# Storing the last row group as two 64-row transfers from two queues in an 8-core masked-attention and layer-norm kernel

**Trace summary.** The page is one execution under the profiler, slowest core; times in us unless marked ns, Lnnn a source line. Parts: engine busy times, 40 slices in busy tenths (PEclk is TensorE's granted clock), DMA queues, the critical chain, the costliest instruction groups (busy, mean ns, idle before and its releaser), DMA issues.

```text
span 229.0 us, 2557 instructions; the slowest of 8 cores (227.8 to 229.0 us)
## 1 busy us (share of the span) xinstructions
PE 222.6 (97%) x994; PEld 184.4 (80%) x994; DVE 193.5 (85%) x214; ACT 118.7 (52%) x135; POOL 20.4 (9%) x16
## 2 busy tenths in 40 slices
PE   8799999999999999999999999999999999999992
PEld 7588888888888888888888888888888888888881
DVE  3589989797099999998899999999999999843763
ACT  2359696553156765763324865655555566310422
POOL 0002300000000000000003006600000000005022
PEclk9999999999999999999999999999999999999999
DMA  7899974006999685773501943414150000000013
GB/s 175 269 327 342 325 248 163 0 3 173 279 312 323 215 284 175 258 218 152 183 0 25 277 138 112 139 44 122 66 183 0 0 3 0 0 0 0 3 46 137
DMA packets 10285, 32.74 MB, mean 143 GB/s; under 512 B 801, under 2 KB 929, under 8 KB 8226
## 3 DMA queue, kind: packets, MB, share of 16 engines
q1 hardware_dynamic: 10274, 32.58, 44.6%
HBM read 31.53 MB, written 1.05 MB: 142 GB/s over the span
## 4 chain that ended last, share of the span: by engine, by line
PE 93%; DMA 3%; DVE 1%; issue 1%; ACT 0%; POOL 0%; SPq 0%; POOLq 0%; ACTq 0%
PE bank L268 29%; PE bank L267 29%; PE bank L269 29%; DMA xw_s<-xw_in 3%; PE bank L284 1%; PE bank L292 1%; PE bank L288 1%; PE bank L402 0%; PE bank L399 0%; PE bank L406 0%; SPq L232 0%; DVE y L845 0%; DVE stats L853 0%; POOLq L90 0%; POOL rs L582 0%
## 5 line engine op out<-in xcount | busy, mean ns | idle before, releaser
L267 PE MATMUL bank<-qp_h,hi 128*128 128x512 f32 x128 | 49.8, 389 | 0.0
L268 PE MATMUL bank<-qp_l,hi 128*128 128x512 f32 x128 | 49.8, 389 | 0.0
L269 PE MATMUL bank<-qp_h,lo 128*128 128x512 f32 x128 | 49.8, 389 | 0.0
L267 PE MATMUL bank<-p_h,hi 128*128 128x512 f32 x124 | 48.2, 389 | 0.0
L268 PE MATMUL bank<-p_l,hi 128*128 128x512 f32 x124 | 48.2, 389 | 0.0
L269 PE MATMUL bank<-p_h,lo 128*128 128x512 f32 x124 | 48.2, 389 | 0.0
L595 DVE TENSOR_TENSOR lo<-raw,hi 128x1024 fp32r<-128x1024 f32 x34 | 41.9, 1240 | 0.1
L443 ACT ACTIVATE hi<-raw 128x1024 fp32r<-128x1024 f32 x34 | 35.4, 1046 | 6.1 <-DMA raw<-keyT_in 6.1
L508 ACT ACTIVATE mag<-t_s 128x1024 f32<-128x1024 f32 (+1 forms) x17 | 17.2, 1012 | 33.3 <-DVE t_s L700 33.3
L524 ACT ACTIVATE p_h<-t_s 128x1024 fp32r<-128x1024 f32 (+1 forms) x17 | 17.2, 1010 | 32.7 <-PE bank L269 32.6
L700 DVE TENSOR_TENSOR t_s<-bank,adj_s 128x1024 f32<-128x1024 f32 (+1 forms) x17 | 19.6, 1156 | 10.9 <-DMA adj_s<-adj_in 7.4
(11 more groups left out here) (101 smaller groups left out, 249.6 us busy)
## 6 DMA issues: line engine op xcount, KB each, us to landing
raw<-keyT_in SPq DMA_DIRECT2D x8, 1024.0 KB, 10.7
adj_s<-adj_in SPq DMA_DIRECT2D x8, 1024.0 KB, 8.8
raw<-value_in SPq DMA_DIRECT2D x8, 1024.0 KB, 6.4
xw_s<-xw_in SPq DMA_DIRECT2D x2, 512.0 KB, 8.9
wk_s<-Wk_in SPq DMA_DIRECT2D x4, 256.0 KB, 9.4
raw<-WmT_in SPq DMA_DIRECT2D x1, 1024.0 KB, 16.9
raw<-Wv_in SPq DMA_DIRECT2D x1, 1024.0 KB, 8.7
y<-x_in SPq DMA_DIRECT2D x1, 1024.0 KB, 7.0
```

Of the source, the lines that this page charges most:

```text
L267: pe.matmul(dst, ah, bh, start=start, stop=False, skip_group_check=True)
L268: pe.matmul(dst, ah, bl, start=False, stop=False, skip_group_check=True)
L269: return pe.matmul(dst, al, bh, start=False, stop=stop, skip_group_check=True)
```

**Timings so far.**

| what | value |
|---|---|
| time, median of 3 runs | 230.56 us (230.36 to 230.94) |
| span of the profiled execution, slowest core | 229.0 us (cores: 227.8 to 229.0) |
| the profiled execution's own time | not recorded apart from its span |
| TensorE busy | 222.6 us, 97% of the span |
| VectorE, ScalarE, GpSimd busy | 193.5, 118.7, 20.4 us |
| DMA packets, bytes | 10285 packets, 32.74 MB |
| granted TensorE clock, by core | 0.995 to 1.000 |
| stores of the output | 4 of 256 KB, all issued by SyncE |

**Task.**

```python
def gnn(query, key, value, adj_matrix, Wq, bq, Wk, bk, Wv, bv, Wm, bm):   # N = 4096, D = 512, float32
    q = query @ Wq.T + bq
    k = key @ Wk.T + bk
    v = value @ Wv.T + bv
    scores = jnp.einsum('nd,md->nm', q, k) / q.shape[0] ** 0.5
    adj_scores = scores * adj_matrix
    adj_scores = jnp.where(jnp.abs(adj_scores) < 1e-05, -1000000000.0, adj_scores)
    prob = jax.nn.softmax(adj_scores, axis=-1)
    x = jnp.einsum('nm,md->nd', prob, v)
    return x @ Wm.T + bm

def reference(x, adj, ...):
    return _layernorm(x + gnn(x, ..., adj, ...), axis=-1)      # output: 4096 x 512 float32
```

**Change tried.** The last group's store of 128 rows becomes two stores of 64 whole rows (128 KB each, the same 2 KB of a row per packet). SyncE issues the one of rows 0 to 63 where it issued the whole before. ScalarE issues the one of rows 64 to 127 on its own queue, behind its last activation; for that it waits, as SyncE does, for VectorE's half of the columns and for its own. The final wait of SyncE asks for one transfer more.

```diff
@@ block.sync @@
             sp.wait_ge(scaled, 1)
             sp.wait_ge(last_scaled, 1)
-            sp.dma_start(out_t[:, G - 1], y[:, G - 1]).then_inc(out_stored, 16)
-            sp.wait_ge(out_stored, 16 * G)
+            upper = slice(0, P // 2)
+            sp.dma_start(out_t[upper, G - 1], y[upper, G - 1]).then_inc(out_stored, 16)
+            sp.wait_ge(out_stored, 16 * (G + 1))
@@ block.scalar @@
             act.activation(y[:, G - 1, HALVES[1]], y[:, G - 1, HALVES[1]], ACT.Copy,
                            scale=rs[:, G - 1:G]).then_inc(last_scaled, 1)
+            lower = slice(P // 2, P)
+            act.wait_ge(scaled, 1)
+            act.wait_ge(last_scaled, 1)
+            act.dma_start(out_t[lower, G - 1], y[lower, G - 1]).then_inc(out_stored, 16)
```

**Estimate beforehand.** The prediction took the last store's 2.0 us (0.75 issue and gap, 0.9 data, 0.35 landing), behind all arithmetic, to set the end. Only issue and gap could shrink: 230.56 - 0.1 was given as 230.45 us, range 230.0 to 231.0.

**Outcome.** Run time stayed within half a per cent, up by 0.32%.

| kernel | time, median (lowest to highest) | landing of the last store behind its issue, median of 8 cores |
|---|---|---|
| before | 230.56 us (230.36 to 230.94) | 2.04 us |
| changed | 231.31 us (231.10 to 231.74) | 2.82 us |

The changed kernel is slower: the ratio is 1.0032, with a 95% interval of 1.0021 to 1.0044, or about 0.75 us. Nothing ahead of the store accounts for it. The store was issued between 225.4 and 226.6 us on the eight cores before, and between 225.6 and 226.5 us now, at 226.0 us on average in both.

A forecast was written before the change was run, and what follows sets the result against it.

The forecast's parts named there:

- old 0.35 us: End of the last store: the landing of the last signal takes 0.35 us and stays as it is after the split.
- The place: Behind all arithmetic, the last group's store: its 2.0 us from issue to landing are all on the path setting the end.
- 230.56 - 0.1: Whole kernel: time before, less 0.1 us of gain taken as the middle, given as 230.45 us.
- data phase of 0.9 us: Middle of the last store: moving 256 KB takes 0.9 us with ramps, at 389 GB/s, and the split leaves it.
- the start can only shrink, or is fixed: Last store's issue and gap, some 0.75 us: at most 0.37 us saved if they go with rows, nothing if fixed.
- The rival: Last store's two transfers don't start side by side, the second's 0.75 us comes on top: 231.3 us; chance of slower 0.07.
- whole start of 0.75 us: Start of the last store: the issue and then a gap without data, until about 227.35 us, some 0.75 us.

**Why the prediction was wrong.**

**The main cause.** The changed kernel took 231.31 us instead of 230.56 because a transfer of 64 adjacent rows starts later and moves slower than one of all 128. The landing of the last store, on the path that sets the end, moved from 2.04 to 2.82 us behind its issue: 0.34 us of later first data, 0.38 us of longer data phase, 0.06 us of the last completion signal, which the prediction left at its old 0.35 us. The upper half stored alone by SyncE, with nothing beside it, landed at 2.27 us, later than the whole group.

**The place was right.** The prediction said that the change acts behind all arithmetic and wholly on the path that sets the end. SyncE's last wait took 0.7 us more, and the store was issued at 226.0 us on average in both kernels. (230.56 - 0.1 is 230.46, not the 230.45 of the forecast; nothing hangs on that.)

**The step that the data phase of 0.9 us stays, because bytes and packets stay and one transfer already fills the DMA engines, failed.** It took a busy share of 1.03 to mean that the rate of 389 GB/s stays, whatever rows a transfer covers. In the changed kernel the share is again about 1, but the rate is 174 to 236 GB/s instead of 389, while the packets of rows 0 to 63 move, because each of them takes 163 ns instead of 87 for the same 2 KB. With the two transfers made of even and of odd rows, the packets went back to 88 ns and the data phase to 0.89 us; with both adjacent halves issued by SyncE alone, all packets took 154 ns. So the data phase grew because of which rows the transfers cover; taking the second queue away did not bring the old one back.

The Trainium skill's page "SBUF — State Buffer", section "Door 1: The DMA port swizzle", says that partitions 0 to 63 reach only 8 of the 16 ports of SBUF that DMA transfers use, with an asymptote of about 218 GB/s. The traces agree for the upper half: 16 engines with 2048 bytes in each 155 ns, as when it was stored alone, are 211 GB/s, and with 163 ns, as in the changed kernel, 201 GB/s (estimates from the packet times). The page's section "Can I just issue two DMAs to hit both halves?" answers that two concurrent transfers, one at partition 0 and one at partition 64, serialize. In the order of their data the trace agrees: the lower half's packets began only as the upper's ended (228.32 to 228.83 us, against 227.68 to 228.51). But in this pair the lower half's packets took 84 ns, the rate of a whole store, so the pair was not at half rate throughout. And the odd rows' packets came behind the even rows' in the same order (227.59 to 228.09 us, against 227.25 to 227.75) at the full rate, so the order alone costs nothing.

**The step "the start can only shrink, or is fixed" failed.** The prediction reasoned that issue and gap go with the number of rows, or are fixed. They grew: 0.54 and 0.56 us of issue instead of 0.33, and first data at 1.15 us instead of 0.81. The even and odd rows had the same (0.54 and 0.57, 1.15); the split by columns, where both transfers keep 128 rows, had 0.33 and 0.37 us, and 0.81. So it comes with 64 rows in a transfer, adjacent or not, and not with a second transfer: the upper half alone took 0.47 us of issue, with first data at 1.10 us. Why a transfer of fewer rows takes longer to issue is not shown by any run; the extra 0.13 us between issue and first data isn't either.

**The rival hit the number, but not the mechanism.** The prediction's slow case was 231.3 us, by two transfers that don't start side by side, so that a whole start of 0.75 us comes on top. They were issued 0.01 us apart, and the 0.75 us came from the three terms above; that the sum equals a second start is chance. A price that fits is no proof of the story behind it.

**The second queue did no harm.** The whole store issued by ScalarE landed at 2.12 us, against 2.04 by SyncE. Two transfers of 128 rows by 256 columns from the two queues landed at 2.11 us. And the second queue even helped the change a little: with both row halves from SyncE the landing was 2.96 us, against 2.82 us.

**What stays open.** In the changed kernel the lower half's packets take only 84 ns each, though its rows are as adjacent as the upper's. They took about 150 ns when SyncE issued them behind the upper half, and as long when SyncE stored rows 64 to 127 of another group with no upper half before them. So the fast lower half comes with the second queue, beside a transfer of the upper rows; why is not shown. Every run also took the same rows of the tile in SBUF and of the output, so whether adjacent rows are slow to read or slow to write was not separated.

**What to carry to other kernels.**

To split a store, cut it along the columns so that each transfer keeps all 128 partitions: that landed at 2.11 us, where the cut along the rows landed at 2.82 and the whole store at 2.04. With one transfer already at 389 GB/s, no split gained anything. Where a tile has to be cut by rows, alternate rows kept the rate (88 ns a packet), though not the early start, and landed at 2.48 us; a half of adjacent rows from one queue had about half the rate (155 ns). The busy share alone does not show the loss: read GB/s or the time of a packet beside it.

**What the runs showed of the hardware that was not expected.**

- Issuing a store of 64 rows took 0.47 to 0.59 us, one of 128 rows 0.33 (SyncE) or 0.36 us (ScalarE), with packets of 2 KB in all of them.
- Half the bytes landed later than all of them: 64 adjacent rows alone at 2.27 us, 128 rows at 2.04 us.
- A DMA share of about 1 stood beside 389 GB/s in one kernel and beside 174 to 236 GB/s in another, with the same size of packet.
- Rows 64 to 127 took about 150 ns a packet from SyncE's queue, and 84 ns from ScalarE's beside the upper rows on SyncE's.
